# Second layer of a two-layer network: folded value and output weights, scores ahead of sums, clipped steps for the spline

**Trace summary.** One profiled execution on the slowest core, in us unless ns is written; L12 is line 12 of the kernel. 1 busy time (PEld: TensorE's weight loads), 2 busy tenths in 40 slices (PEclk: granted clock), 3 DMA queues, 4 the chain that ended last, 5 costly groups with the idle time before them and its releaser, 6 DMA issues. The chain is left out here.

```text
span 846.9 us, 16700 instructions
## 1 busy us (share of the span) xinstructions
PE 595.8 (70%) x5246; PEld 421.7 (50%) x5246; DVE 556.8 (66%) x1957; ACT 430.8 (51%) x916; POOL 221.9 (26%) x267
## 2 busy tenths in 40 slices
PE   4588928418999997999899963509945543774771
PEld 3377815105666564666566642408943341442460
DVE  8512253816777776899699957831248999354897
ACT  2133514317888885888688841204524433543532
POOL 1743420003900580075000007173432002012000
PEclk9979958859999998999899986557976656998655
DMA  9579428999799969987845200855530000000001
GB/s 262 154 240 328 134 59 247 354 268 260 211 360 284 257 217 349 225 213 270 241 113 145 77 14 0 234 158 163 176 107 0 1 0 1 0 1 1 0 0 50
DMA packets 132133, 130.74 MB, mean 154 GB/s; under 512 B 29152, under 2 KB 109040, under 8 KB 131408
## 3 DMA queue, kind: packets, MB, share of 16 engines
q1 hardware_dynamic: 126208, 97.27, 41.4%
q0 software_dynamic: 3728, 31.36, 9.5%
q10 hardware_dynamic: 2112, 1.05, 0.5%
HBM read 73.38 MB, written 52.88 MB: 149 GB/s over the span
## 5 line engine op out<-in xcount | busy, mean ns | idle before, releaser
L1307 DVE CUSTOM_DVE_ANT_0 l0am_prob<-l0am_ps_s,l0am_bias 128x512 f32<-128x512 f32 x256 | 161.9, 688 | 66.0 <-PE l0am_ps_s L1384 38.5
L1223 ACT ACTIVATE l0am_prob<-l0am_prob,l0am_neg_top 128x512 f32<-128x512 f32 x256 | 172.2, 729 | 25.4 <-DVE l0am_neg_top L1307 25.4
L1396 PE MATMUL l0am_ps_t<-c_ident,l0am_prob 128*128 128x128 f32 x1024 | 139.7, 281 | 0.0
L1396 PEld LDWEIGHTS l0am_ps_t<-c_ident,l0am_prob 128*128 128x128 f32 x1024 | 115.4, 143 | 16.8 <-issue 15.9
L1384 PE MATMUL l0am_ps_s<-l0am_ks,l0am_qs 32*128 32x512 f32 x512 | 76.8, 670 | 37.2 <-DVE l0am_neg_top L1307 26.6
L1217 ACT COPY l0am_probT<-l0am_ps_t 128x512 f32<-128x512 f32 x128 | 69.2, 589 | 55.2 <-PE l0am_ps_t L1396 55.2
L1294 DVE COPY l0am_probT<-l0am_ps_t 128x512 f32<-128x512 f32 x128 | 82.0, 682 | 4.3 <-PE l0am_ps_t L1396 4.3
L691 DVE COPY l0f_xsT<-l0f_psT 128x128 f32<-128x128 f32 x46 | 13.4, 292 | 102.6 <-PE l0f_psT L775 102.6
L566 ACT ACTIVATE l0f_h<-l0f_psU,l0f_experts 128x128 f32<-128x128 f32 x184 | 52.6, 368 | 46.4 <-PE l0f_psU L785 46.4
L1409 PE MATMUL l0am_ps_c<-l0am_probT,l0am_v 128*9 128x128 f32 x2048 | 69.2, 277 | 0.9 <-issue 0.9
L1021 POOL TENSOR_TENSOR l0am_near<-l0am_rows_q,l0am_rows_k 128x352 f32<-128x352 f32 (+7 forms) x24 | 31.3, 1341 | 135.2 <-DMA l0am_rows_k<-position_k 135.2
(11 more groups left out here) (307 smaller groups left out, 1048.7 us busy)
## 6 DMA issues: line engine op xcount, KB each, us to landing
l0am_bias<-near_terms SPq DMA_DIRECT2D x128, 192.0 KB, 4.0
near_terms<-l0am_near POOLq DMA_DIRECT2D x3, 6144.0 KB, 20.3
l0f_mine<-l0f_experts SPq DMA_DIRECT2D x46, 256.0 KB, 3.0
l0am_rows_k<-position_k SPq DMA_DIRECT2D x16, 448.0 KB, 6.7
near_terms<-l0am_near POOLq DMA_DIRECT2D x2, 3072.0 KB, 10.8
position_q<-l0am_rows SPq DMA_DIRECT2D x20, 224.0 KB, 3.9
l0am_rows_q<-position_q SPq DMA_DIRECT2D x20, 224.0 KB, 4.6
position_k<-l0am_rows SPq DMA_DIRECT2D x20, 224.0 KB, 4.5
```

The lines of the kernel that those rows point to most:

```text
L1223: nc.scalar.activation(prob[:, k, :], prob[:, k, :], ACT.Exp, bias=neg_top[:, k:k + 1], scale=-1.0)\
L1307: dve.tensor_tensor_reduce(out=prob[:, k, :], in0=ps_s[:, j, :], in1=bias[:, j, at:at + S], scale=-1.0, scalar=HUGE, op0=ALU.add, op1=ALU.min,
L1396: last = pe.transpose(ps_t[:, u % 2, i, :], prob[:, u % SLOTS_, i * P:(i + 1) * P], ident[:, :])
```

**Timings so far.**

| | us |
|---|---|
| time, median of 3 | 850.74 (850.14 to 851.04) |
| the profiled execution's own time | 848.76 |
| its span | 846.9 |
| causal phase, first statistics to last sum | 703.8 to 776.5 |
| second spline phase, first statistics | from 777.2 |
| TensorE, VectorE, ScalarE busy | 595.8, 556.8, 430.8 |

**Reference program.**

```
def calibrate(scores):                       # 8 knots, sigmoid in [0, 1]
    at  = sigmoid(scores / (temperature + 1e-6)) * 7
    low = clip(int(at), 0, 6)
    return knots[low] + (at - low) * (knots[low + 1] - knots[low])

def spline_block(x):                         # per token
    cluster = argmax(calibrate(x @ cluster_sigs.T))        # of 8
    tile    = cluster * 8 + argmax(calibrate(x @ sigs.T)[its 8 tiles])
    comp    = tanh(gelu(x @ cw1 + cb1) @ cw2 + cb2)
    mag     = relu(comp @ w1[tile] + b1[tile]) @ w2[tile] + b2[tile]
    y       = x + mag * directions[tile] * out_scale
    return layernorm(y) * gamma + beta

def causal_block(x):                         # per batch of 512 tokens
    k, q = rotate(x @ Wk + bk), rotate(x @ Wq + bq)
    v    = x @ Wv + bv
    wei  = softplus(k @ q.T / sqrt(128)), lower triangle kept
    return (wei @ v) @ Wp + bp

x = x + 0.5 * spline_block(layernorm(x))
x = x + causal_block(layernorm(x))
x = x + 0.5 * spline_block(layernorm(x))
```

**Change tried.** Four parts. (1) A calibration becomes: sigmoid, seven differences `7 * sig - i`, each clipped to 0..1, times the rise of its segment, summed, plus the first knot. (2) The product of the value and output weights is computed once while the weights are prepared, and likewise that of the value bias. (3) With it the sum over the values, with the weights as the stationary operand, gives the block's result at once; copy and projection go. (4) In the causal phase every engine's order is moved so that the next batch's first two scores stand ahead of the sum of this batch.

```
 class LayerOneWeights: multiply(pe)
-        pe.transpose(self.ps, self.sigs[:, :], self.ident[0:SIGS, 0:SIGS]).then_inc(self.sigsT_psum, 1)
+        pe.transpose(self.ps[:, 0:SIGS], self.sigs[:, :], self.ident[0:SIGS, 0:SIGS])
+        pe.transpose(self.ps[:, D:2 * D], self.w_v[:, :], self.ident[:, :])
+        pe.transpose(self.ps[:, 2 * D:3 * D], self.b_v[:, :], self.ident[:, :]).then_inc(self.turned_psum, 1)
+        pe.wait_ge(self.v_turned, 1)
+        pe.matmul(self.ps[:, 0:D], self.turned_v[:, 0, :], self.w_p[:, :], start=True, stop=True)
+        pe.matmul(self.ps[:, D:2 * D], self.turned_v[:, 1, :], self.w_p[:, :], start=True, stop=True).then_inc(self.folded_psum, 1)
 shape(dve)
...
+        dve.tensor_copy(self.turned_v[:, :, :], self.ps[:, D:3 * D].rearrange("p (n d) -> p n d", n=2)).then_inc(self.v_turned, 1)
...
+        dve.wait_ge(self.folded_psum, 1)
+        dve.tensor_copy(self.w_v[:, :], self.ps[:, 0:D])
+        done(dve.tensor_copy(self.b_v[:, :], self.ps[:, D:2 * D]))
 spline_phase: calibrate(n, h)
                     done(dve.reciprocal(sig[:, :], plus[:, :]))
-                    done(dve.tensor_scalar(at[:, :], sig[:, :], float(KNOTS - 1), None, ALU.mult))
-                    done(dve.tensor_scalar(big[:, :], at[:, :], KNOTS - 1.75, ROUNDER, ALU.min, ALU.add))
-                    done(dve.scalar_tensor_tensor(above[:, :], big[:, :], ROUNDER, at[:, :], ALU.subtract, ALU.is_gt))
-                    done(dve.scalar_tensor_tensor(low[:, :], big[:, :], ROUNDER, above[:, :], ALU.subtract, ALU.subtract))
-                    dve.tensor_tensor(frac[:, :], at[:, :], low[:, :], ALU.subtract)
-                    done(dve.tensor_tensor(seg[:, :, :], low[:, :].unsqueeze(2).broadcast_to((*flat, KNOTS - 1)),
-                                           lw.segment_ids[:, 0:KNOTS - 1].unsqueeze(1).broadcast_to((*flat, KNOTS - 1)), ALU.is_equal))
-                    both = (*flat, 2, KNOTS - 1)
-                    done(dve.tensor_tensor(picked[:, :, :, :], seg[:, :, :].unsqueeze(2).broadcast_to(both),
-                                           lw.steps[:, :, :].unsqueeze(1).broadcast_to(both), ALU.mult))
-                    done(dve.tensor_reduce(value[:, :, :], picked[:, :, :, :], AX.X, ALU.add))
-                    done(dve.tensor_tensor(rise[:, :], frac[:, :], value[:, :, 1], ALU.mult))
-                    done(dve.tensor_tensor(gates[:, :, :].rearrange("p t k -> p (t k)"), value[:, :, 0], rise[:, :], ALU.add))
+                    wide = (*flat, KNOTS - 1)
+                    done(dve.scalar_tensor_tensor(reach[:, :, :], sig[:, :].unsqueeze(2).broadcast_to(wide), float(KNOTS - 1),
+                                                  lw.segment_ids[:, 0:KNOTS - 1].unsqueeze(1).broadcast_to(wide), ALU.mult, ALU.subtract))
+                    done(dve.tensor_scalar(passed[:, :, :], reach[:, :, :], 0.0, 1.0, ALU.max, ALU.min))
+                    done(dve.tensor_tensor(climbed[:, :, :], passed[:, :, :], lw.steps[:, :].unsqueeze(1).broadcast_to(wide), ALU.mult))
+                    done(dve.tensor_reduce(rise[:, :], climbed[:, :, :], AX.X, ALU.add))
+                    done(dve.tensor_scalar(gates[:, :, :].rearrange("p t k -> p (t k)"), rise[:, :], lw.knots[:, 0:1], None, ALU.add))
 causal_phase: ScalarE
-                    soften(b, 0)
-                    soften(b, 1)
-                    if b + 2 < B:
-                        normalise(b + 2)
                     soften(b, 2)
                     soften(b, 3)
+                    if b + 1 < B:
+                        soften(b + 1, 0)
                     if b + 2 < B:
                         copy_xT(b + 2)
-                    copy_out(b)
+                    if b + 1 < B:
+                        soften(b + 1, 1)
+                    if b + 3 < B:
+                        normalise(b + 3)
 causal_phase: VectorE (its prologue: rotations and values of batch 0 now ahead of statistics(3) and refine(2), refine(3))
-                    weigh(b, 0)
-                    weigh(b, 1)
-                    if b + 1 < B:
-                        rotate(b + 1, 0)
                     weigh(b, 2)
                     if b + 1 < B:
                         rotate(b + 1, 1)
                     weigh(b, 3)
                     if b + 1 < B:
                         bias_values(b + 1)
+                        weigh(b + 1, 0)
                     add_y(b)
+                    if b + 1 < B:
+                        weigh(b + 1, 1)
+                    if b + 2 < B:
+                        rotate(b + 2, 0)
 causal_phase: TensorE
                 def gather(b):
...
-                    for j in range(T):
-                        pe.wait_ge(wei_masked, T * b + j + 1)
-                        last = pe.matmul(ps_out[:, P * j:], v[:, b % 2, j, :], weiT[:, b % 2, j, P * j:],
-                                         start=(j == 0), stop=(j == T - 1), skip_group_check=True)
-                    last.then_inc(out_psum, 1)
-                def project(b):
...
+                    for i in range(T):
+                        pe.wait_ge(wei_masked, T * b + i + 1)
+                        for j in range(i + 1):
+                            last = pe.matmul(ps_out[:, P * i:P * i + P], weiT[:, b % 2, j, P * i:P * i + P], v[:, b % 2, j, :],
+                                             start=(j == 0), stop=(j == i))
                     last.then_inc(y_psum, 1)
...
+                score(0, 0)
+                score(0, 1)
+                keys_and_queries(1, 0)
                 for b in range(B):
-                    score(b, 0)
-                    score(b, 1)
-                    if b + 1 < B:
-                        keys_and_queries(b + 1, 0)
                     score(b, 2)
                     if b + 1 < B:
                         keys_and_queries(b + 1, 1)
                     score(b, 3)
                     if b + 1 < B:
                         values(b + 1)
+                        score(b + 1, 0)
+                        score(b + 1, 1)
                     if b + 2 < B:
                         turn(b + 2)
                     gather(b)
-                    project(b)
+                    if b + 2 < B:
+                        keys_and_queries(b + 2, 0)
```

More of the change, by code:

```diff
@@ L47 @@
 PARAMS = DIR_AT + D
-ROUNDER = 2.0 ** 23
 POOL_TILES_FROM = 12
@@ L1570, in __init__ @@
         self.cw1, self.cb1, self.cw2, self.cb2 = sb("cw1", [P, COMP]), sb("cb1", [COMP, 1]), sb("cw2", [COMP, 2]), sb("cb2", [P, 2])
-        self.knots, self.steps = sb("knots", [P, KNOTS]), sb("steps", [P, 2, KNOTS - 1])
+        self.knots, self.steps = sb("knots", [P, KNOTS]), sb("steps", [P, KNOTS - 1])
         self.temp, self.neg_rate, self.out_scale = sb("temp", [P, 1]), sb("neg_rate", [P, 3]), sb("out_scale", [P, 1])
@@ L1613, in __init__ @@
         self.loaded = ctx.enter_context(nc.semaphore(f"{name}_loaded"))
-        self.chain, self.sigs_ready, self.sigsT_psum = sem("chain"), sem("sigs_ready"), sem("sigsT_psum")
+        self.turned_v = sb("turned_v", [P, 2, D])
+        self.chain, self.sigs_ready, self.turned_psum = sem("chain"), sem("sigs_ready"), sem("turned_psum")
+        self.v_turned, self.folded_psum = sem("v_turned"), sem("folded_psum")
     @contextmanager
@@ L1619, in scratch @@
         with self.nc.psum_tensor("l1w_ps", [P, S], F32) as ps:
-            self.ps = ps[:, 0:SIGS]
+            self.ps = ps
             yield
@@ L1644, in shape @@
         scale = float(D) ** -0.5
-        dve.tensor_copy(self.steps[:, 0, :], self.knots[:, 0:KNOTS - 1])
-        dve.tensor_tensor(self.steps[:, 1, :], self.knots[:, 1:], self.knots[:, 0:KNOTS - 1], ALU.subtract)
+        dve.tensor_tensor(self.steps[:, :], self.knots[:, 1:], self.knots[:, 0:KNOTS - 1], ALU.subtract)
         dve.tensor_scalar(self.gamma[:, :], self.gamma[:, :], 0.5, None, ALU.mult)
@@ L1659, in shape @@
         dve.tensor_scalar(rate[:, 0:1], rate[:, 2:3], -1.0, None, ALU.mult)
-        dve.wait_ge(self.sigsT_psum, 1)
-        done(dve.tensor_copy(self.score_w[:, CLUSTERS:], self.ps))
+        dve.wait_ge(self.turned_psum, 1)
+        done(dve.tensor_copy(self.score_w[:, CLUSTERS:], self.ps[:, 0:SIGS]))
+        dve.tensor_copy(self.turned_v[:, :, :], self.ps[:, D:3 * D].rearrange("p (n d) -> p n d", n=2)).then_inc(self.v_turned, 1)
         done(dve.tensor_reduce(sums[:, 0, :], self.score_w[:, CLUSTERS:].rearrange("p (c j) -> p c j", c=CLUSTERS), AX.X, ALU.add))
@@ L1690, in spline_phase @@
         e = sb("e", [P, 2, TILES, 8])
[L1691 to L1695, removed]
+        plus, sig = sb("plus", [P, N]), sb("sig", [P, N])
+        reach, passed = sb("reach", [P, N, KNOTS - 1]), sb("passed", [P, N, KNOTS - 1])
+        climbed, rise = sb("climbed", [P, N, KNOTS - 1]), sb("rise", [P, N])
         gates = sb("gates", [P, HALF, 8])
@@ L2064, in causal_phase @@
         weiT = sb("weiT", [P, 2, T, S])
-        outT = sb("outT", [P, 2, S])
         ps_turn = ps("ps_turn", [P, S])
@@ L2077, in causal_phase @@
```

(42 more changed lines are left out.)

**Effect.** Faster: a run takes 3.0% less time than it did.

The changed kernel took 822.68 us (median of 10 runs) against 849.05 us in the same comparison: a ratio of 0.9695, 95% interval 0.9672 to 0.9718, 26.4 us faster by the medians. The profiled execution took 818.54 us, its span is 816.7 us.

A forecast was written before the change was run, and what follows sets the result against it. The prediction took three end stages, two spline phases and the causal phase between, each as a serial chain whose savings leave the span: 850.7 - 11 (spline) - 10.5 (causal) gives 829 us, range 822 to 836.

The forecast's parts named there:

- 11 us less from the spline phases: Both spline phases at the end: 5.6 us less in each from shorter calibrations on VectorE's chain, 11 us in all.
- 10.5 from the causal phase: Causal phase between the spline phases: shorter batch steps and end save 10 to 11 us, entered as 10.5.
- A calibration costs 3.4 us instead of 5.35, three are on the chain, 5.6 us a phase.: Spline phases, VectorE: each calibration 1.9 us less, three of four on the chain, 5.6 us a phase.
- steps of 12 us where they were 15.0: Causal phase, third score to third score: 12 us steps, about 3 us for each of three boundaries, 1.5 at the end.
- TensorE's work was put at nearly 11 us a batch: Causal phase: TensorE was estimated to have nearly 11 us of work left in a batch, hence steps of 12 us.
- Slower, if the causal phase fell to half clock.: Causal phase at half clock: 11 us of matmuls a batch become 22, total about 861 us; slower given 0.02.
- Folding costs under 1 us, as it runs while results are still fetched.: Weight preparation: folding the weights runs while results are still fetched and costs under 1 us.

**Why the prediction was right, and where it was short.**

The forecast was 829 us, 822 to 836: 11 us less from the spline phases and 10.5 from the causal phase, taken off 850.7 us. 822.68 us lies at the lower edge. The main cause of the 26.4 us is that the serial chain of each of the three stages got shorter, and the parts nearly add. The shorter calibration gives 10.6 us: with the old one put back alone the two spline phases went from 61.0 and 64.3 to 66.3 and 69.7 us, and the kernel took 834.68 us. In the causal phase, 73.6 us before, folding the weights takes copy and projection out from behind each sum, and the new order puts the next batch's scores and first softenings beside TensorE's other work. Together they give 14.9 us; folding alone gave 8.1 (832.76 us), the order alone 7.6 (831.24 us).

- *A calibration costs 3.4 us instead of 5.35, three are on the chain, 5.6 us a phase.* Right: it now runs from 764.08 to 767.59, 3.5 us, and the phases are 5.3 and 5.4 us shorter. The Trainium skill, "VectorE: DVE Perf Modes", in the section on the TRN2 errata, gives (N + 151) / 0.96 ns for a float32 addition of two tensors, an estimated 624 ns at 448 elements; the trace agrees with 625 for the product of that length. There was luck in the 5.6 us: the forecast did not ask where TensorE takes over, and the gain ended within 0.2 us of it. In the second spline phase VectorE's first choice is ready at 782.87 us and TensorE's compression is done at 783.1. With 1.09 us more taken out of every calibration the time stayed at 822.70 us; with half the compression out as well it fell to 819.15.

```profile
764.08 0.20 DVE L1849 TENSOR_SCALAR l1f_plus<-l1f_e 128x64 f32<-128x64 f32 x1 [1.44 <-ACT l1f_e L1771]
...
767.59 0.22 DVE L1864 TENSOR_REDUCE l1f_best<-l1f_gates 128x8 f32<-128x64 f32 x1
...
782.18 0.69 DVE L1883 TENSOR_TENSOR l1f_tile_hot<-l1f_chosen 128x512 f32<-128x512 f32 x1
```

- *From one batch's third score to the next one's, steps of 12 us where they were 15.0: 3 us for each of three boundaries and 1.5 at the end, 10 to 11 us.* This is the term that failed, by size: 14.9 us. The boundaries gave 5.5, 4.2 and 3.6 us and the end 2.7; the stretch ahead of the first third score took back 1.05. Two things were mis-sized. The 15.0 us step was taken for all, but the first step was 16.5, the third 12.2 and the end 9.0 us long, the first and the end with slow sums: 3.79 and 4.01 us at granted clocks of 0.59 and 0.57, where the one between took 2.32 at 1.00. A second trace of the old kernel shows them again, and the changed kernel has none. And TensorE's work was put at nearly 11 us a batch, which is what the old step had with the projection still in it, 10.7 us; without its 1.16 us TensorE is busy 9.4 to 9.5 us, and the first two steps are 11.0 and 10.75 us. The two slow sums are an estimated 3.2 of the 4.4 us beyond the forecast (3.79 + 4.01 - 2 x 2.32). So without them the causal phase would have gained an estimated 11.7 us, 1.2 above the 10.5: steps shorter than forecast, 2.9 us in all, less the 1.05 of the first stretch and 0.5 at the end.

Sums of the first, second and last batch, the kernel before:

```profile
731.67 3.79 PE L2272 MATMUL l1a_ps_out<-l1a_weiT,l1a_v 128*128 128x512 f32 x8
...
748.15 2.32 PE L2272 MATMUL l1a_ps_out<-l1a_weiT,l1a_v 128*128 128x512 f32 x8
...
769.90 4.01 PE L2272 MATMUL l1a_ps_out<-l1a_weiT,l1a_v 128*128 128x512 f32 x8
```

- *Slower, if the causal phase fell to half clock.* The opposite came: granted clock 1.00 from the first batch's third score to the end, where the old order had 0.90 and 0.81 in its first step and at its end.
- *Folding costs under 1 us, as it runs while results are still fetched.* Right: the preparation grew from 3.8 to 5.3 us on VectorE, and its wait for the fetched results behind it shrank from 2.62 to 1.16 us, so the cost is near nothing.

The 1.05 us ahead of the first batch's third score are a new wait: ScalarE's deviation of the last batch stands behind the first softening in its order, so VectorE's refinement waits, and with it the first weighing, which ends the stretch. Timeline of the changed kernel:

```profile
713.39 0.28 ACT L2091 ACTIVATE l1a_newton<-l1a_mv,c_eps 128x4 f32<-128x4 f32 x1
...
713.94 0.16 DVE L2167 TENSOR_TENSOR l1a_newton<-l1a_newton 128x4 f32<-128x4 f32 x1 [1.93 <-ACT l1a_newton L2093]
...
714.82 1.17 DVE L2196 SCALAR_TENSOR_TENSOR l1a_weiT<-l1a_ps_wei,l1a_soft 128x512 f32<-128x512 f32 x2
```

That this wait costs the whole 1.05 us was read from the trace, not tried. It goes with the order: from the first score to the third it is 5.15 us in the changed kernel and in the new order unfolded, against 3.85 us before and 3.84 folded in the old order.

**What to carry to other kernels.**

When one engine's chain is shortened, find beforehand where the next engine's chain into the same point ends: here the gain of 5.3 us a phase ended within 0.2 us of that point, and the next 3.3 us bought nothing. In a loop over batches, size every step by itself, the first, the inner ones and the last, with its own granted clock; one inner step with a sum at full clock, taken for all, left out an estimated 3.2 of 14.9 us. When work is removed, take its time out of the sum for the busiest engine too. Taking work off a serial chain and moving the next batch's work beside it added up almost fully here, 8.1 and 7.6 us to 14.9; the busiest engine, TensorE, still had 1.35 of a 10.75 us step idle.

**What the hardware showed that was not expected.**

- The compression's 32 short matmul records took 4.0 us in the kernel before and 7.0 us in the changed one, in both spline phases; in the second the granted clock was 0.92 and 0.50. The shorter calibration alone does not account for it: with the old calibration put back the records took 3.9 us in the first phase and 7.0 in the second, and with the new order but no folding, which has the shorter calibration, 4.1 and 4.0. What decides stays open. In that last kernel the phases were 60.8 and 64.1 us long against 61.0 and 64.3, as TensorE waited 2.56 and 2.17 us for VectorE's choice instead. So the 0.2 us between the two chains holds only with the compression at half clock; at the higher one VectorE ends last by over 2 us.

```profile
662.40 3.89 PE L2002 MATMUL l1f_banks<-l1w_cw,l1f_hT 32*128 32x2 f32 x32
...
787.38 6.98 PE L2002 MATMUL l1f_banks<-l1w_cw,l1f_hT 32*128 32x2 f32 x32
```

- An idle stretch alone does not tell the clock: TensorE sat idle for 3.2 us ahead of the turn and the sum of the first and of the second batch in the kernel before, and the sum took 3.8 us in one and 2.3 us in the other, in two traces alike; with the weights folded and the order kept the first batch's sum was at full clock, 2.40 us, after the same 3.2 us. What sets it apart stays open. The Trainium skill, "TensorE: Matmul & The Clock Gate", in the section on what is actually happening, has a clock of two levels set by recent activity; the levels agree, with granted clocks of 1.00 in the second batch's sum and 0.50 in the changed kernel's compression. These rows do not show what the activity must be.
